# Source rows of the free places of a padded edge list, and store counts of two tables in one stage

### What is the reference?

```python
h = jnp.maximum(_layernorm(x), 0.0)
x = x + _L0(h, edge_index, edge_attr_32, ...)   # messages of x[src] and attributes, summed by dst
h = jnp.maximum(_layernorm(x), 0.0)
x = x + _L1(h, rel_emb, w_neighbor, w_loop, src, dst, edge_type)  # two passes: (h[src] + rel[type]) summed by dst
h = jnp.maximum(_layernorm(x), 0.0)
msg_sum = segment_sum(h[src], dst)
x = x + (beta * msg_sum) @ W_lin.T
h = jnp.maximum(_layernorm(x), 0.0)
def mp(h):                                      # row, col = src, dst
    return relu(segment_sum(h[col], row) / deg[:, None])
h = mp(h @ W1.T + b1)
h = mp(h @ W2.T + b2)
return x + h @ W3.T + b3
```

### Which lines change?

The filling of both tables no longer names source row 0 in every free place. The place in lane p names row 97 p (N // P = 97) of the table; VectorE works out p from two constants, adds 97 p to the field of the source row in `fill_d`, and 256 x 97 p + 128 (row and lane packed in one integer) to `fill_s`. The lane numbers of the free places are as before, so they add nothing to any sum.

In stage 4 the stores of g1t count on semaphores of their own (`g1_stored`), and `rows_stored` counts the stores of x3 alone. SyncE's order in the stage is now: x3 rows of step j, loads of step j + 2, g1t rows of step j - 1. VectorE waits for a store of x3 ahead of writing `TM2`, and for a store of g1t ahead of writing `G`. The decoding of the packed source order into `idx` and `loc` stands ahead of stage 4 instead of behind it, and two turns of the stage's loop are written out instead of one.

```diff
--- before.py
+++ after.py
@@ -127,7 +127,8 @@
         trow = acc_view(8 * C, T)
         etyf = trow
         fill_d = acc_view(8 * C + T, FILL * RD)
-        fill_s = acc_view(8 * C + T + FILL * RD, FILL * RS).bitcast(I32)
+        fill_f = acc_view(8 * C + T + FILL * RD, FILL * RS)
+        fill_s = fill_f.bitcast(I32)
         regroup = acc_view(0, T // NRB * RD)
         assert T // NRB * RD <= 5 * C
 
@@ -318,6 +319,7 @@
         post_gelu = sem("post_gelu")
         result_ready = sem("result_ready")
         rows_stored = [sem(f"rows_stored{k}") for k in range(2)]
+        g1_stored = [sem(f"g1_stored{k}") for k in range(2)]
         result2_ready = sem("result2_ready")
         product2_read = sem("product2_read")
 
@@ -358,8 +360,8 @@
 
                 lo, hi = int(peel_first), n - int(peel_last)
 
-                if peel_first:
-                    self.part(lambda: body(0))
+                for first in range(lo):
+                    self.part(lambda: body(first))
                 with self.eng.Fori(lo, hi) as i:
                     self.at, self.k = self.done + (i - lo) * per, 0
                     body(i)
@@ -395,7 +397,7 @@
             return (TT if slot < W else 0) + (n - 2) * TT // 2 + j + 1
 
 
-        STORES = [0, 2, 1, 2, 2, 1, 1]
+        STORES = [0, 2, 1, 2, 1, 1, 1]
         LOADS = [0, 1, 1, 2, 1, 0, 1]
 
         def stored(n, m=0):
@@ -413,6 +415,8 @@
 
             for k in range(2):
                 eng.wait_ge(rows_stored[k], stored(n))
+                if n == 5:
+                    eng.wait_ge(g1_stored[k], 16 * HALF)
 
         def more(j):
 
@@ -536,6 +540,32 @@
                 body(HALF - 1)
 
 
+            def stage4():
+                load, x3_out = loads_of((X, x2)), to_rows(x3, TM2)
+
+                def g1_out(j, k):
+                    sp.wait_ge(result2_ready, SECOND[4] * NT + 1 + j)
+                    sp.sem_inc(sp_turn)
+                    sp.dma_start(node_rows(g1t, j), seven(G[k])).then_inc(g1_stored[k], 16)
+
+                def body(m):
+                    for k in range(2):
+                        j = 2 * m + k
+                        sp.wait_ge(result_ready, 4 * NT + 1 + j)
+                        sp.sem_inc(sp_turn)
+                        x3_out(j, k)
+                        if more(j + 2):
+                            load(j + 2, k)
+                        if not (isinstance(j, int) and j == 0):
+                            g1_out(j - 1, 1 - k)
+                load(0, 0)
+                load(1, 1)
+                body(0)
+                with sp.Fori(1, HALF - 1) as m:
+                    body(m)
+                body(HALF - 1)
+                g1_out(NT - 1, 1)
+
             def x_rows(j):
 
                 wait(sp, h_ready, j)
@@ -599,7 +629,7 @@
             sp.wait_ge(sums_copied, 3 * NT)
             sp.dma_start(acc[:, 0:T].bitcast(I32), rec_s.rearrange("(p r) w -> p (r w)", p=P)[:, 0:T]).then_inc(regrouped, 16)
             sp.wait_ge(sums_added, groups(5))
-            stage(4, loads_of((X, x2)), to_rows(x3, TM2), to_rows(g1t, G))
+            stage4()
             sp.wait_ge(sums_added, groups(6))
             stage(5, None, to_rows(g2t, TM2))
             sp.wait_ge(sums_added, groups(7))
@@ -1202,9 +1232,18 @@
             v.memset(pay_d[0], 0.0)
             v.memset(pay_d[1], 0.0).then_inc(fill_ready, 1)
             straight(v.memset(fill_d, 0.0))
-            v.memset(fill_s, P)
-            v.memset(fill_d.rearrange("p (r w) -> p r w", w=RD)[:, :, 1], -1.0).then_inc(fill_ready, 1)
+            fill_rows = fill_d.rearrange("p (r w) -> p r w", w=RD)
+            v.memset(fill_rows[:, :, 1], -1.0)
+            straight(v.memset(fill_f, 0.0))
             dve.wait_ge(shapes_in, 32)
+            number, row, packed = (small[:, k:k + 1] for k in range(3))
+            straight(v.tensor_tensor(ping[0], ident, iota, ALU.mult))
+            straight(v.tensor_reduce(number, ping[0], AX, ALU.add))
+            straight(v.tensor_scalar(row, number, float(N // P), None, ALU.mult))
+            straight(v.tensor_scalar(packed, row, 256.0, float(P), ALU.mult, ALU.add))
+            straight(v.tensor_scalar(fill_rows[:, :, 0], fill_rows[:, :, 0], row, None, ALU.add))
+            straight(v.tensor_scalar(fill_f, fill_f, packed, None, ALU.add))
+            v.tensor_copy(fill_s, fill_f).then_inc(fill_ready, 1)
             v.tensor_copy(cbf[:, 0:4 * P], consts[:, :])
             straight(v.tensor_scalar(rest_b, lower, -1.0, 1.0, ALU.mult, ALU.add))
 
@@ -1784,8 +1823,9 @@
                 normalise(TM2[k], H[k], TMP)
                 v.tensor_scalar(H[k], H[k], 0.0, None, ALU.max).then_inc(h_ready, 1)
 
-            def table_rows(j, k):
+            def table_rows(j, k, m):
                 dve.wait_ge(product2, 2 * NT + 1 + j)
+                wait(dve, g1_stored[k], 16 * m)
                 v.tensor_tensor(three(G[k]), pair[2][:, 0:BW].rearrange("p (b f) -> p b f", b=B), every(rows128[:, 3, :]), ALU.add).then_inc(result2_ready, 1)
 
             def stage4(m):
@@ -1793,17 +1833,16 @@
                     j = 2 * m + k
                     mixed(j, k, m)
                     if not (isinstance(j, int) and j == 0):
-                        table_rows(j - 1, 1 - k)
-            ch.run(HALF, stage4, 2 * LN, peel_first=True)
-            table_rows(NT - 1, 1)
-            all_stored(dve, 5)
-
+                        table_rows(j - 1, 1 - k, m - 1 + k)
             dve.wait_ge(regrouped, 16 * (NRB + 1))
             r = acc[:, 0:T].bitcast(I32)
             v.tensor_scalar(idx[:, 0:T], r, 8, None, ALU.arith_shift_right)
             straight(v.tensor_scalar(r, r, 255, None, ALU.bitwise_and))
             straight(v.tensor_copy(loc[:, :], r))
             dve.sem_inc(columns_ready)
+            ch.run(HALF, stage4, 2 * LN, peel_first=2)
+            table_rows(NT - 1, 1, HALF - 1)
+            all_stored(dve, 5)
             dve.wait_ge(sums_copied, 4 * NT)
             tiles(5, off_s)
             node_totals(1, off_s)
```

### Where does the old version spend its time?

How to read it: one execution, slowest core, us unless ns; L and a number is a source line. 1 busy time by engine, 2 the same in 40 slices (tenths; PEclk the granted TensorE clock), 3 DMA queues, 4 the chain that set the end, 5 groups by cost and what they waited for, 6 DMA issues and landing times. The chain is left out here.

```text
span 17793.9 us, 257667 instructions
## 1 busy us (share of the span) xinstructions
PE 10810.9 (61%) x55629; PEld 8587.6 (48%) x55629; DVE 10635.2 (60%) x39352; ACT 2575.9 (14%) x6436; POOL 12705.5 (71%) x13124
## 2 busy tenths in 40 slices
PE   3444354799999259999677774444446777644444
PEld 1111110677777235555566664333336666633333
DVE  7666797899999776666444446444444444344444
ACT  0000000444444124444100000000000000000000
POOL 4777767666666777777777777777746777667775
PEclk7555555999999679999755556555555555555555
DMA  3111110233333212222422224222232222322224
GB/s 119 37 37 37 43 38 29 83 94 94 94 94 93 36 43 52 52 52 52 61 52 52 52 52 81 52 52 52 52 59 60 52 52 52 47 62 52 52 52 70
DMA packets 912575, 1045.38 MB, mean 59 GB/s; under 512 B 451104, under 2 KB 720296, under 8 KB 909602
## 3 DMA queue, kind: packets, MB, share of 16 engines
q0 software_dynamic: 446464, 793.91, 19.9%
q1 hardware_dynamic: 463586, 242.56, 4.9%
q10 hardware_dynamic: 2240, 6.40, 0.1%
HBM read 909.11 MB, written 132.86 MB: 59 GB/s over the span
## 5 line engine op out<-in xcount | busy, mean ns | idle before, releaser
L1525 DVE TENSOR_TENSOR acc<-acc,pair 128x128 f32 (+1 forms) x9984 | 3286.7, 329 | 5131.5 <-PE pair L973 3572.5
L973 PE MATMUL pair<-work 128*128 128x128 f32 x16640 | 3901.2, 408 | 4016.0 <-DMA work<-h_rows,idx 1932.3
L670 POOL DMA_INDIRECT work<-h_rows,idx x4992 | 4770.7, 956 | 1580.7 <-issue 1282.1
L973 PEld LDWEIGHTS pair<-work 128*128 128x128 f32 x16640 | 3364.8, 300 | 4367.8 <-issue 3797.2
L656 POOL DMA_INDIRECT work<-tab_p,idx x1664 | 1656.4, 995 | 811.0 <-issue 460.3
L670 POOL DMA_INDIRECT work<-l3a_rows,idx x1664 | 1579.6, 949 | 754.3 <-issue 391.1
L636 POOL DMA_INDIRECT rec_d<-work,small x1568 | 1530.1, 976 | 682.1 <-issue 662.9
L670 POOL DMA_INDIRECT work<-l3b_rows,idx x1664 | 1581.2, 950 | 595.1 <-issue 389.3
L1514 DVE TENSOR_SCALAR work<-consts,loc 128x128 f32<-128x128 f32 x6656 | 1486.5, 298 | 686.6 <-DVE acc L1525 685.1
L1009 PE MATMUL pair<-work,rel 128*128 128x512 bf16 x4992 | 1152.1, 381 | 0.0
L1111 PE MATMUL pair<-w1b,work 128*128 128x256 f32 x3328 | 1008.8, 385 | 54.7 <-DVE work L1639 34.6
(11 more groups left out here) (258 smaller groups left out, 14224.7 us busy)
## 6 DMA issues: line engine op xcount, KB each, us to landing
work<-h_rows,idx POOLq DMA_INDIRECT x4992, 2.6
rec_d<-acc SPq DMA_DIRECT2D x8, 3762.0 KB, 46.2
acc<-rec_d SPq DMA_DIRECT2D x13, 2304.0 KB
work<-rec_d SPq DMA_DIRECT2D x208, 144.0 KB, 2.4
work<-tab_p,idx POOLq DMA_INDIRECT x1664, 3.0
work<-l3a_rows,idx POOLq DMA_INDIRECT x1664, 2.5
work<-l3b_rows,idx POOLq DMA_INDIRECT x1664, 2.5
rec_d<-work,small POOLq DMA_INDIRECT x1568
```

Source lines behind the costliest of these rows:

```text
L670: pool.indirect_dma_start(out=ring_128[:, slot, :], out_offset=None, in_=TABLES[n][:, :], in_offset=bass.IndirectOffsetOnAxis(ap=idx[:, t: ...
L973: last = mm(pair[h][:, at + c * P:at + (c + 1) * P], ring_128[:, slot + c, :], cols(sel_p[s], c), start=True, stop=True)
L1525: return v.tensor_tensor(dst, dst, srcv, ALU.add)
```

### How long did it take before?

| | before |
|---|---|
| median of 3 (lowest to highest) | 17775.23 us (17724.06 to 17779.02) |
| the profiled execution, its span | 17795.68 us, 17793.9 us |
| GpSimd busy | 12705.5 us (71%) |
| TensorE matmuls busy | 10810.9 us (61%) |
| VectorE busy | 10635.2 us (60%) |
| gathers from the three kinds of h table (L670) | 4992 of 956 ns |
| DMA over the span | 59 GB/s |

### Faster or slower?

Faster: a run takes 0.67% less time than it did.

| | before | after |
|---|---|---|
| median (lowest to highest), 4 runs each | 17775.83 us (17724.06 to 17779.02) | 17643.98 us (17641.41 to 17651.38) |
| ratio, 95% interval | | 0.9933 [0.9915, 0.9952] |
| span of the profiled execution | 17793.9 us | 17649.6 us |

The change makes the kernel 132 us (0.7%) faster; by the interval of the ratio the gain is 85 to 151 us. The time lies in the forecast range, 16 us from its upper end; the forecast gain of 178 us was a third too large.

What follows compares the result with a forecast made beforehand. Bound by gather landings in the pass tails and VectorE's store waits in stage 4. Terms 127 + 8 + 40 + 3 = 178 us, so 17,775 - 178 = 17,597 us; likeliest 17,600, range 17,555 to 17,660 us.

Steps and rivals of the forecast that it cites:

- lanes that all read one row: Last fourteen groups of each gather pass: rows of their own return 6.82 us a group to 5.00, 127 us for five passes.
- The way to slower: Free tiles: 128 evenly spaced rows collide worse than one row, 8.5 us a group, 17,850 us in all; slower given 0.02.
- The term of stage 4: Stage 4: with separate counts VectorE's 12 waits for second-table stores go, 40 us; column decoding moved into a TensorE wait, 3 us.
- the column decoding: Three instructions of 1.0 us move from behind stage 4 into a 4.6 us wait for TensorE at its start: 3 us.
- every microsecond of a tail comes off the end: Ends of the five gather passes: the sum counted the tails' saving in full, 25 us a pass, 127 us.
- the message pass: Tiles of some 90 us there run at 99 against 107 matmuls in 20 us, 7%, taken as 8 us gained.
- The instructions added in front: Ahead of the passes: the few added instructions are absorbed in waits for edge attributes, at no cost.

### Why was the prediction right in direction and too large in size?

**The main cause: lanes that all read one row.** The edge lists end in some 50 tiles without an edge, and before the change all 128 lanes of such a tile gathered row 0 of the node table. In pass 6 the last fourteen groups of four gathers took 95.45 us then and 70.49 us with a row per lane, 6.8 against 5.0 us a group, and it was so in each of the five gather passes: 475 us of tails in sum became 352, a gain of 123 us. (These sums and the means below are over eight profiles: three with one row for all free places, namely the kernel before, the change of stage 4 alone and the changed kernel with row 6000, and five with a row per lane, namely the changed kernel twice, the rows changed alone, and twice the changed kernel with row p.) The prediction had read 127 us for this from the same timeline, so this term was right. That the shared row is the cause, and not where row 0 lies or how far the rows lie apart, two kernels show: with every free place naming row 6000 the tails were 475.0 us again, and with lane p naming row p, 128 neighbours, they were 351.2 us. With the rows changed and nothing else the kernel took 110 us less than the kernel before on the same chip (80 to 141 by its 95% interval). The rest of the gain, 44 us, is stage 4's.

**How it can be seen before any run.** Two windows of pass 6 before, one in its body and one in its tail; the last two numbers are the share of the DMA engines and GB/s:

```profile
17000.00:17500.00 500.00, 204.57 (x796) 176.79 (x795) 203.64 (x796) 0.00 (x0) 378.68 (x399) 0.50 0.21 52
17640.00:17720.00 80.00, 24.69 (x96) 21.36 (x96) 22.96 (x88) 0.00 (x0) 41.82 (x45) 0.50 0.90 38
```

A gather's 128 rows cost the sixteen engines 0.90 x 16 x 6.82 / 4 = 24.6 us of engine time in the tail and 0.21 x 16 x 5.00 / 4 = 4.2 us in the body, 0.19 and 0.033 us a row. GpSimd issues a gather every 1.25 us, and as long as the landings keep up the engines' share costs no time; with one row for all they no longer do, and TensorE waits 4.4 to 5.3 us for them ahead of each group instead of 2.8 to 3.1. The Trainium skill, in "HBM Reference" under "Specifications (TRN2)", has a core streaming alone at about 425 GB/s; no run here comes near that (the page of the profile shows 120 GB/s at most in any of its 40 slices). Engines that are busy 0.90 of the time at 38 GB/s, where the same kernel moves 119 in its first slice, are not at the end of a bandwidth.

**The way to slower did not come.** The prediction had feared that 128 evenly spaced rows, 97 x 512 = 49,664 bytes apart and the same in each free tile, collide worse than one row. They were as quick as neighbours: 17610.05 us with row 97 p against 17611.66 us with row p in lane p, on one chip. The Trainium skill, in "DMA: Bandwidth & Descriptors" under "Latency and other measured facts", reports slower copies at row pitches of 2 MiB and more in powers of two; a pitch of 49,664 bytes is none of these, and the two times show no cost of it. A pitch of that kind was not run.

**The term of stage 4 was right.** The stores of g1t counted on the semaphores of the x3 stores, and VectorE waited for them ahead of a buffer that they do not read. The prediction took 40 us for VectorE's twelve waits on the stores of the second table, and 3 us for the column decoding that moves into a wait for TensorE. From the last group of pass 4 to the first of pass 5 it was 236.2 us before and 191.4 us after, 44.8 less; a step of the stage, from one store of g1t to the next, took 14.8 us and takes 11.3. With this part alone the kernel took 44 us less (27 to 61 by the interval). The decoding stands where it was expected: VectorE's timeline after has its three instructions between the last sum and a remaining wait of 1.40 us for TensorE, where 4.6 us had been.

```profile
13154.67 1.03 DVE L1839 TENSOR_SCALAR idx<-acc 128x1664 int32<-128x1664 int32 x1
13155.61 1.02 DVE L1840 TENSOR_SCALAR acc<-acc 128x1664 int32<-128x1664 int32 x1
13156.66 1.03 DVE L1841 CAST loc<-acc 128x1664 f32<-128x1664 int32 x1
13159.09 1.90 DVE L1820 SCALAR_TENSOR_TENSOR work<-pair,beta,work 128x128 f32<-128x128 f32 x7 [1.40 <-PE pair L1096]
```

**A step that missed, by 7 us: that every microsecond of a tail comes off the end.** The sum of 178 us counted the five tails in full, as if what follows a pass began with TensorE's last group. After passes 2 and 3 it does not. GpSimd there places the later edges of the second order, 100 and 190 indirect DMAs of about 1.3 us, before it may gather again, and it starts them right after its last gather. In a slow tail it was far ahead of the landings. Before, at the end of pass 3:

```profile
10839.87 0.95 POOL L670 DMA_INDIRECT work<-h_rows,idx  x1 [0.31 <-issue]
10841.12 1.00 POOL L645 DMA_INDIRECT rec_s<-later_s  x1 [0.30 <-issue]
```

After:

```profile
10806.33 0.95 POOL L700 DMA_INDIRECT work<-h_rows,idx  x1 [0.30 <-issue]
10807.58 1.00 POOL L675 DMA_INDIRECT rec_s<-later_s  x1 [0.30 <-issue]
```

TensorE's last group of the pass began at 10860.06 us before and at 10809.01 us after, so GpSimd's lead with its last gather was 20.2 us and is 2.7 us. Those 17.5 us of placing used to lie under the slow landings, and now part of them lies in the gap. After pass 2 the first gather of the next pass used to wait for the stage's last store, and now the placing is what lasts longest. Before and after:

```profile
8740.07 6.76 POOL L670 DMA_INDIRECT work<-h_rows,idx  x1 [11.35 <-DMA h_rows<-work]
```

```profile
8714.08 0.96 POOL L675 DMA_INDIRECT rec_s<-later_s  x1 [0.30 <-issue]
8715.35 0.97 POOL L700 DMA_INDIRECT work<-h_rows,idx  x1 [0.30 <-issue]
```

In the mean of the three profiles with one row and the five with a row per lane the gap after pass 2 grew from 154.9 to 157.8 us and the one after pass 3 from 251.9 to 256.1 us. That is 7 us given back. Where nothing is placed between two passes, the filling made no difference: after pass 5 the gap was 76.9 us in the mean with one row and 76.6 us with a row per lane. No kernel with fewer placings was run, so their part in this is read from the timelines and not tried.

**What of the size stays open.** The 7 us are the smaller part of what was missing. By the traces the rows should bring 123 us in the tails, less 7 in the gaps, and 8.5 in the message pass, whose last 56 gathers GpSimd issued in 96 to 99 us with one row and in 88.7 us with a row per lane: 124 us. (The prediction put 8 us for the message pass, where its own 7% of 90 us make 6; that it came so close is luck.) Pass 2 started 14 us earlier with a row per lane, at 6462 us in the mean of the five against 6475 of the three; the other 5 us arose ahead of the message pass, whose first gather started at 3136 to 3150 us with one row and at 3132 to 3147 us with a row per lane. The instructions added in front cost nothing that can be seen there. With the 45 us of stage 4 the traces make it 169 us, close to the 178 of the prediction.

Timed, the rows brought 110 us alone, and 146 - 44 = 102 us as the difference of two others; the whole change brought 132 us in the first timing (85 to 151 by the interval) and 146 us in a second one (117 to 176). The 14 to 22 us that the rows and the 23 to 37 us that the whole lack are no cost that a trace shows: the bodies of the five passes add up to 10,035 to 10,058 us with one row and 10,044 to 10,071 us with a row per lane, 2 us apart in the mean, and eight profiles spread over 36 us without regard to the filling. In its profile of the first timing the changed kernel had the longest bodies of all eight, 17 us longer than the kernel before; the same program had 10,044 us in its other profile. Executions of one kernel lie that far apart (17652 and 17693 us with the rows changed alone, 17724 and 17779 us for the kernel before), and a forecast to better than 30 us was not to be had from one trace of one execution. So what made the timed gain smaller than the traces' sum stays open, and it may be scatter. The range of 105 us left room for it. That the changed kernel took 17610.05 us in the second timing, 10 us from the forecast 17,600, confirms nothing: the kernel before was 20 us quicker there as well.

### What carries over to other kernels?

Where an indexed gather has free places, give each lane a row of its own: padding that names row 0 makes every lane of a wholly free tile read one row, and here that cost 1.8 us in each group of four gathers, with row 0 and with row 6000. Look for it at the ends of the lists, as a DMA share that rises while the rate falls; tiles that are only partly free cost no time here, as the bodies of the passes were 2 us apart in 10,050 with either filling. And give two stores that leave different buffers counts of their own: 40 us of waits were for a buffer that the waiting instruction did not write. When a slow end of a pass is mended, see which engine the next one really waits for before all of it is booked as gain.

### What did the runs show of the hardware that was not expected?

Reads of one row of 512 bytes by all lanes came at 512 rows in 6.8 us, one every 13 ns, from the first node table to the last and for row 0 and row 6000 alike (94 to 96 us for fourteen groups in fifteen passes), while reads of different rows took the engines 0.033 us each and not 0.19, a sixth. It made no difference whether the different rows lay 512 or 49,664 bytes apart (351.4 and 351.6 us of tails). That it is the same 13 ns in every pass would fit a place where the reads of one row queue up one behind another, but this is a guess: whether there is such a place, and where, no run here tells, nor how few lanes must share a row for it to show.
